# Order of the first loads and of the plain products in a two-layer graph kernel

### What is the reference?

```python
# 4096 nodes, 128 features; adj is 4096 x 4096 float32
h = relu(layernorm(x))
ax1, ax2 = adj @ h, adj @ x2                     # layer 0, two branches
out1 = mlp3((2 + eps1) * ax1, W1, b1)            # three layers of relu(. @ W.T + b)
out2 = mlp3((2 + eps2) * ax2, W2, b2)
x = x + concat(out1, out2) @ Wm.T + bm
h = relu(layernorm(x))                           # layer 1
node = h @ W1_                                   # 16 coefficients for each node
y = einsum("nk,nkf->nf", node, einsum("nc,kcf->nkf", h, W2_))
out = x + relu(adj @ y + node @ b)
```

### What was edited?

The first load (512 KB) brought the first group of x2 and the first group of x; now it brings the first group of x2 and the first tile of chunk 0. The first group of x comes in a load of its own, into the place of that tile in slot 0, and the second tile of chunk 0 in another. The loads behind them are reordered: x2's second group and chunks 2 and 3 come earlier, x's second to fourth groups later. TensorE does the plain products of x2 with chunks 0 to 3 first, and then those of h; before, they alternated by two chunks. Two of the ten products of the identity are gone. VectorE does the low half of chunk 5 and of x2's fourth group ahead of the statistics of x's fifth and sixth groups. The load into slot 7 no longer waits for the first group of h.

```diff
--- before.py
+++ after.py
@@ -82,7 +82,8 @@
 
 
     PLAIN = 4
-    WARM = 10
+    WARM = 8
+
 
     FIRST_SLOT = 7
 
@@ -164,8 +165,9 @@
             return (b - OPEN + rounds + 1) * 16
 
         x2_raw = staged
-        first_x2, first_x = (adj_raw[:, FIRST_SLOT, n * BLOCK:(n + 1) * BLOCK].rearrange("p (t d) -> p t d", t=TILES)
-                             for n in range(2))
+        first_x2, first_x = (adj_raw[:, slot, 0:BLOCK].rearrange("p (t d) -> p t d", t=TILES)
+                             for slot in (FIRST_SLOT, 0))
+        first_tile = adj_raw[:, FIRST_SLOT, BLOCK:2 * BLOCK]
 
         late_psums = [staged[:, n, :].rearrange("p (k f) -> p k f", k=QK) for n in range(2)]
 
@@ -192,6 +194,7 @@
         lo_ready = sem("lo_ready")
         chunk_used = sem("chunk_used")
         first_in = sem("first_in")
+        first_x_in = sem("first_x_in")
         x_in = [sem(f"x_in{n}") for n in range(len(X_LOADS))]
         x2_in = [sem(f"x2_in{n}") for n in range(QUARTERS)]
         square_in = sem("square_in")
@@ -281,13 +284,15 @@
                 sp.dma_start(x2_raw[:, n, :], pair_w[:, n * BLOCK:(n + 1) * BLOCK]).then_inc(pair_in[n], 16)
 
             sp.dma_start(adj_raw[:, FIRST_SLOT, :], first).then_inc(first_in, 16)
-            load_chunk(0, 0)
+            sp.dma_start(first_x, x[:, 0:TILES, :]).then_inc(first_x_in, 16)
+
+            sp.dma_start(adj_raw[:, 0, BLOCK:2 * BLOCK], adj_t[0, 0][:, BLOCK:2 * BLOCK]).then_inc(raw_full[0], 16)
             load_chunk(0, 1)
+            load_x2(1)
+            load_chunk(0, 2)
             load_x(1)
-            load_x2(1)
+            load_chunk(0, 3)
             load_x(2)
-            load_chunk(0, 2)
-            load_chunk(0, 3)
             load_x2(2)
             load_chunk(0, 4)
             load_x(3)
@@ -296,7 +301,6 @@
             load_x(4)
             load_chunk(0, 6)
 
-            sp.wait_ge(normed_ready, 1)
             sp.wait_ge(x2_lo_ready, 1)
             sp.wait_ge(chunk_used, TILES // PER_CHUNK)
             load_chunk(0, FIRST_SLOT)
@@ -785,7 +789,7 @@
 
             def x_halves(g):
                 if g == 0:
-                    ve.wait_ge(first_in, 16)
+                    ve.wait_ge(first_x_in, 16)
                 else:
                     ve.wait_ge(x_in[X_LOAD_OF[g]], 16)
                 done = row_halves(x_tile, tiles_of(g))
@@ -827,8 +831,8 @@
                                         ALU.subtract).then_inc(square_lo_ready, 1)
 
             work = plan([(4, lambda: x2_lo_part(2)), (4, lambda: h_lo_part(2)),
-                         (4, lambda: x_halves(4)), (4, lambda: x_halves(5)), (5, lambda: x_moments(3)),
-                         (5, lambda: x2_lo_part(3)), (6, lambda: h_lo_part(3)), (6, lambda: x_scale(3)),
+                         (5, lambda: x2_lo_part(3)), (5, lambda: x_halves(4)), (5, lambda: x_halves(5)),
+                         (5, lambda: x_moments(3)), (6, lambda: h_lo_part(3)), (6, lambda: x_scale(3)),
                          (7, lambda: x2_lo_part(4)), (7, lambda: x_halves(6)), (8, lambda: h_lo_part(4)),
                          (8, lambda: x_halves(7)), (8, lambda: x_moments(4)), (9, lambda: x2_lo_part(5)),
                          (9, lambda: x_scale(4)), (9, eps_plus_2), (10, lambda: h_lo_part(5)),
@@ -1041,12 +1045,15 @@
             def plain(acc, rows_of, c):
                 for n in range(PER_CHUNK):
                     k = c * PER_CHUNK + n
-                    done = nc.tensor.matmul(acc[:], rows_of(k), adj_raw[:, c, n * BLOCK:(n + 1) * BLOCK],
-                                            start=(k == 0), stop=False)
+                    tile = first_tile if k == 0 else adj_raw[:, c, n * BLOCK:(n + 1) * BLOCK]
+                    if k == 1:
+                        pe.wait_ge(raw_full[0], 16)
+                    done = nc.tensor.matmul(acc[:], rows_of(k), tile, start=(k == 0), stop=False)
                 return done
 
             def plain_x2(c):
-                pe.wait_ge(raw_full[c], 16)
+                if c > 0:
+                    pe.wait_ge(raw_full[c], 16)
                 group = c * PER_CHUNK // TILES
                 if group == 0:
                     pe.wait_ge(first_in, 16)
@@ -1062,12 +1069,10 @@
             pe.wait_ge(consts, 3)
             for _ in range(WARM):
                 nc.tensor.matmul(bank[7][:, 0:P], ident[:], ident[:], start=True, stop=True)
-            for group in range(PLAIN * PER_CHUNK // TILES):
-                chunks = range(group * TILES // PER_CHUNK, (group + 1) * TILES // PER_CHUNK)
-                for c in chunks:
-                    plain_x2(c)
-                for c in chunks:
-                    plain_h(c)
+            for c in range(PLAIN):
+                plain_x2(c)
+            for c in range(PLAIN):
+                plain_h(c)
             for c in range(PLAIN, CHUNKS - 1):
                 first_block_x2(c)
                 first_block_h(c)
@@ -1170,7 +1175,7 @@
 
     x, x2 = by_partition(inputs["x"]), by_partition(inputs["L0_gnn_x2"])
     arrays = {
-        "first": plain(np.concatenate([x2[:, :TILES], x[:, :TILES]], axis=1)).reshape(P, -1),
+        "first": plain(np.concatenate([x2[:, :TILES].reshape(P, BLOCK), adj_t[0, 0, :, 0]], axis=1)),
         "x": x,
         "adj_t": plain(adj_t).reshape(blocks, chunks, P, PER_CHUNK * BLOCK),
         "x2": x2,
```

### What does the profiler show before the change?

How to read it: one execution, slowest core, us unless ns; L and a number is a source line. 1 busy time by engine, 2 the same in 40 slices (tenths; PEclk the granted TensorE clock), 3 DMA queues, 4 the chain that set the end, 5 groups by cost and what they waited for, 6 DMA issues and landing times.

```text
span 687.0 us, 9978 instructions
## 1 busy us (share of the span) xinstructions
PE 680.7 (99%) x3094; PEld 560.9 (82%) x3094; DVE 556.9 (81%) x1079; ACT 390.8 (57%) x536; POOL 13.8 (2%) x35
## 2 busy tenths in 40 slices
PE   8999999999999999999999999999999999999997
PEld 5788888888888888888888888888888888888885
DVE  6986679569866966886697679679988999999996
ACT  5887433641653364245427433753886767777774
POOL 0100000000000000000000000000001000000000
PEclk9999999999999999999999999999999999999999
DMA  8995443453345245434524543595689989999961
GB/s 331 397 368 180 164 150 116 165 179 115 122 154 182 92 153 161 144 120 155 183 95 149 171 146 111 176 295 170 218 318 413 336 308 326 412 409 410 409 265 31
DMA packets 47546, 151.15 MB, mean 220 GB/s; under 512 B 5104, under 2 KB 9360, under 8 KB 47520
## 3 DMA queue, kind: packets, MB, share of 16 engines
q1 hardware_dynamic: 46144, 146.56, 59.9%
q0 software_dynamic: 1376, 4.29, 1.7%
HBM read 144.54 MB, written 6.29 MB: 220 GB/s over the span
## 4 chain that ended last, share of the span: by engine, by line
PE 98%; DMA 1%; DVE 0%; ACT 0%; issue 0%; SPq 0%; ACTq 0%; DVEq 0%
PE bank L949 29%; PE bank L951 29%; PE bank L950 29%; PE bank L1005 2%; PE bank L1044 2%; PE bank L994 2%; PE bank L992 2%; PE bank L991 2%; PE bank L1019 1%; DMA adj_raw<-adj_t 1%; PE bank L1012 1%; PE bank L1106 0%; DVE node_b_new L934 0%; DVE normed L939 0%; ACT act_f L441 0%; ACT act_hi L443 0%
## 5 line engine op out<-in xcount | busy, mean ns | idle before, releaser
L651 DVE TENSOR_TENSOR adj_lo<-adj_raw,adj_hi 128x1024 fp32r<-128x1024 f32 x220 | 264.6, 1221 | 42.1 <-ACT adj_hi L427 39.2
L427 ACT ACTIVATE adj_hi<-adj_raw 128x1024 fp32r<-128x1024 f32 x188 | 198.0, 1063 | 156.2 <-PE bank L951 154.0
L949 PE MATMUL bank<-adj_hi,h_hi 128*128 128x512 f32 x504 | 199.3, 396 | 0.1
L951 PE MATMUL bank<-adj_hi,h_lo 128*128 128x512 f32 x504 | 196.3, 390 | 0.0
L950 PE MATMUL bank<-adj_lo,h_hi 128*128 128x512 f32 x504 | 196.2, 389 | 0.0
L951 PEld LDWEIGHTS bank<-adj_hi,h_lo 128*128 128x128 f32 x504 | 94.6, 188 | 20.0
L949 PEld LDWEIGHTS bank<-adj_hi,h_hi 128*128 128x128 f32 x504 | 94.7, 188 | 19.6 <-ACT act_hi L443 0.5
L950 PEld LDWEIGHTS bank<-adj_lo,h_hi 128*128 128x128 f32 x504 | 94.7, 188 | 18.5
L949 PE MATMUL bank<-adj_hi,x_hi 128*128 128x512 f32 x248 | 97.0, 391 | 0.0
L951 PE MATMUL bank<-adj_hi,x_lo 128*128 128x512 f32 x248 | 96.5, 389 | 0.0
L950 PE MATMUL bank<-adj_lo,x_hi 128*128 128x512 f32 x248 | 96.5, 389 | 0.0
(11 more groups left out here) (114 smaller groups left out, 572.5 us busy)
## 6 DMA issues: line engine op xcount, KB each, us to landing
adj_raw<-adj_t SPq DMA_DIRECT2D x224, 512.0 KB, 4.4
more_raw<-adj_t SPq DMA_DIRECT2D x32, 512.0 KB, 9.2
x_kept<-x_new POOLq DMA_DIRECT2D x8, 256.0 KB, 2.8
node_b_kept<-node_b_new POOLq DMA_DIRECT2D x8, 256.0 KB, 3.2
x<-x_kept SPq DMA_DIRECT2D x8, 256.0 KB, 4.0
node_b<-node_b_kept SPq DMA_DIRECT2D x8, 256.0 KB, 5.2
staged<-x SPq DMA_DIRECT2D x7, 256.0 KB, 10.1
y<-x SPq DMA_DIRECT2D x3, 512.0 KB, 11.3
```

The costliest lines, as they stand in the source:

```text
L427: nc.scalar.activation(adj_hi[:, c % RING, :], adj_raw[:, c % RAW_RING, :], ACT.Copy).then_inc(hi_ready, 1)
L651: nc.vector.tensor_tensor(adj_lo[:, c % RING, :], adj_raw[:, c % RAW_RING, :] if raw is None else raw, adj_hi[:, c % RING, :].bitcast(F32) ...
L949: nc.tensor.matmul(acc, hi, right_hi, start=start, stop=False)
L951: return nc.tensor.matmul(acc, lo, right_hi, start=False, stop=stop)
```

### How fast was the old version?

| | |
|---|---|
| time, median of 3 runs | 688.87 us (688.64 to 689.28) |
| profiled execution: its time, its span | 688.68 us, 687.0 us |
| TensorE busy | 680.7 us (99%) |
| VectorE busy | 556.9 us (81%) |
| ScalarE busy | 390.8 us (57%) |
| mean of all DMA traffic | 220 GB/s |
| TensorE on the chain that ended last | 98% of the span |

### What was predicted before the run?

TensorE was taken to bound the kernel from 5.92 us. Its 0.4 us, VectorE's remaining 0.1 us and some tenths in less lucky chunks gave 0.4 to 0.9 us more: 689.4 us, range 688.2 to 690.6.

### What happened to the run time?

New time over old: 1.0035, so close to no change.

The changed kernel takes 691.39 us (median of 6 runs, 690.84 to 691.82) against 688.87 us (also of 6 runs): a ratio of 1.0035, 95% interval 1.0024 to 1.0046, so 2.5 us slower. The profiled execution took 691.36 us, its span is 689.7 us (before 688.68 and 687.0).

What follows compares the result with a forecast made beforehand.

Steps and rivals of the forecast that it cites:

- the second cost: On VectorE: x's second group comes later, its statistics 2 us late, of which about 0.1 us was to reach the time.
- the strongest way to a slower kernel: VectorE, full until 40 us, keeps its lag of 2 us or more and TensorE waits for low halves: 690.9 us.
- the early product: At TensorE's start: one product of 0.88 us runs before chunk 0 is complete, then is lost in waits.
- TensorE would end the plain products 0.4 us late: End of the plain products on TensorE: 20.3 in place of 19.9 us, through waits for chunks.
- the landing of chunk 1 at 7.3 us: In the first loads: chunk 1, with 1536 KB including all ahead of it, there at about 7.3 us as before.
- the 364 KB per us of the forecast: Load rate from chunks 1 and 4 of the kernel before; it put chunks 2 and 3 at 9.4 and 11.5 us.
- the statistics of x's second group would begin at 10.1 us: On VectorE: the group comes with 2560 KB at 10.1 us, where its statistics began at 8.12.
- the lag of VectorE, 2 us: After x's second group: a wait of 0.89 us at 18.88 us takes up part, leaving a lag of 1.1 us.
- The margin was read at chunk 9: Chunk 9's low half was ready at 33.6 us, 0.6 us ahead of its products, and so absorbs part of VectorE's lag.

### Why was the prediction wrong?

The forecast was 689.4 us, no change by 0.2%. The measured time is 691.39 us, above the range (688.2 to 690.6), and slower by 0.35%; a slower kernel had a chance of 0.20. The mechanism that decides was named, as the second cost and again as the strongest way to a slower kernel (690.9 us), but it was taken for small.

The main cause is the new order of the loads, which sets VectorE back: x's second group is now loaded behind chunk 2. Its statistics begin at 10.93 us in place of 8.12, VectorE and ScalarE have nearly no slack from there to 27 us, and TensorE waits 1.54 us for the low half of chunk 6, which it then uses 2.75 us later than before. The kernel before with only the order of these loads changed takes 691.04 us, 2.2 of the 2.5 us. The changed kernel with only the order of the products put back takes 691.22 us, the same within the intervals. In the profiles of all seven kernels that differ from the one before, the time lost is what TensorE had lost when it began chunk 6, to within 0.14 us.

Point by point:

- That the early product would run before chunk 0 is complete was right: the first product starts at 5.05 us in place of 5.92. That it would be lost in waits was right too.
- That TensorE would end the plain products 0.4 us late was too small: it was 1.17 us. What failed is the landing of chunk 1 at 7.3 us, carried over from the old loads because as many bytes are ahead of it. Chunks 1, 2 and 3 were usable at 8.4, 10.3 and 12.2 us, where I had 7.3, 9.4 and 11.5; behind chunk 1 the loads came faster than the 364 KB per us of the forecast (1536 KB in 3.82 us, 402 KB per us). The delay is there with the split of the first loads alone, all orders as before: chunk 1 is usable at 8.16 us, with 279 GB/s moved from 5.0 to 6.5 us in place of 414. In one of the six profiles with split loads it was usable at 7.49 us, so that its size varies.
- That the statistics of x's second group would begin at 10.1 us was low by the same error; they began at 10.93.
- The step that cost the forecast: the lag of VectorE, 2 us, was said to shrink to 1.1, because VectorE's wait of 0.89 us at 18.88 us would take up the rest. It was 2.81 us at the statistics, 2.53 us right behind that wait and 3.00 us at chunk 6's low half: 0.28 us was taken up and not 0.89. That wait is for ScalarE, and ScalarE itself waits for VectorE's statistics, so it was late too and the wait came again, with 0.69 us. Most of what was taken up is ScalarE's idle stretch for chunk 4's load (0.18 us before, none now), and that load does not wait for VectorE. An idle stretch of an engine is slack only if its releaser does not move with the engine.
- The margin was read at chunk 9 (0.6 us), but the kernel before was narrower earlier: chunk 5's low half was done at 22.26 us (21.05 and 1.21) and used at 22.31, chunk 6's at 24.72 (23.50 and 1.22) and used at 25.03, margins of 0.05 and 0.3 us. The change puts chunk 5's low half ahead of the statistics of x's fifth and sixth groups, so that chunk 6's is the first behind them: a lag of 3.0 less 0.3 is 2.7, which is what TensorE shows (2.75).
- The new order of VectorE's work, which I did not price, adds little: it puts 0.47 us back on the lag between the wait and chunk 6's low half (2.53 to 3.00 us). With it put back the wait goes from chunk 6 to chunk 5 and the kernel takes 691.22 us, no difference that can be told; the traces give about 0.3 us.

TensorE's own waits are hidden under VectorE's lag and not added to it; but they are close behind. With x's second group loaded ahead of x2's, its statistics began 1.68 us earlier and the wait for chunk 6's low half fell to 0.34 us, but the wait for chunk 2 grew to 1.97 us and ScalarE waited for a buffer that TensorE still read, and the kernel still took 690.74 us. So the second group's load alone is not worth the whole 2.5 us: it is the first bound of several. With the whole old order of the loads and the new order of the products it took 693.35 us. The new order of products thus needs chunks 2 and 3 early and VectorE needs x early, and none of the orders tried brings both. The early tile without the rest is worth nothing that can be told (689.29 us, ratio 1.0008, 0.9998 to 1.0018).

What stays open is why the split loads move fewer bytes in nearly the same busy time, and why one of six profiles shows it least. They have rows of 2 KB in each partition where the whole ones have 4 KB, but no run changed the length of the rows alone.

### What carries over to other kernels?

When loads share a full queue, moving one ahead moves another back: ask for each load that is put back which engine it feeds, and follow that engine to the narrowest place where the bound engine needs its result. Slack counts only where the engine waits for something that is not itself downstream of it; where two engines hand work to each other, a lag passes nearly whole (2.5 of 2.8 us here). And a term that goes by the landing of loads is read from a trace with the same sizes and sequence of loads, or given a wider range.

### What did the runs show of the hardware?

The wait for a load can cost twice. In the changed kernel with the old order of the loads TensorE's weight loads stood idle for 2.78 us after waits of 1.22 and 1.07 us, and the granted clock was then 0.50 from 13 to 15 us (1.2 in place of 2.4 GHz), a pass of 512 columns taking 0.85 in place of 0.43 us. In the changed kernel itself, with waits of at most 1.32 us, the clock stayed at 1.00 in the whole stretch, and it stayed there too with a wait of 1.97 us in the kernel with x's second group ahead of x2's. All three have eight products of the identity. Two stretches of the changed kernel:

```profile
6.50:8.50 2.00, 1.51 (x4) 0.47 (x3) 1.52 (x11) 0.34 (x2) 0.00 (x0) 1.00 0.98 378
10.00:14.00 4.00, 4.00 (x9) 1.54 (x9) 2.56 (x16) 1.48 (x5) 0.00 (x0) 1.00 1.04 416
```

(Busy times of the engines, granted clock, DMA share, GB/s of the changed kernel.) The Trainium skill, page "TensorE: Matmul & The Clock Gate", section "HAM oscillation — how this bites in real kernels", describes the same course: a wait for a load lets the clock fall, and the products after it start slow. The trace of that one kernel agrees, with 0.85 against 0.43 us.

The rate of a busy queue is not fixed: stretches of 1.5 and 2 us between 5 and 10 us (the kernel before, the changed one and that with the early tile alone) moved 239 to 430 GB/s at a DMA share of 0.93 to 1.07, so that the share alone does not tell what arrives. The time at which a load lands also varied between executions with the same loads in the same order: x's second group was there at 10.93 us in the changed kernel's profile, at 10.43 us with only the order of the products put back and at 11.61 us with only VectorE's order put back.
